# A gated cross-attention and sparse FFN block: the two batches of a pair weighted in turn, with new order tables

## The chip, the cores and the metric

The kernel runs on one core of one Trainium2 chip. The metric is the device time of one execution in microseconds; before the change its median is 637.6 us over 3 runs (637.56 to 638.53).

## The reference, cut to what matters

```python
# x, ctx: (32, 64, 512) float32;  B = 32 batches, C = 64 rows, N = 512
def attention(Q, V, ...):              # Q = layernorm(x), V = ctx
    q = Wq @ Q + bq;  k = Wk @ V + bk  # (B, 32, 512)
    v = Wv @ V + bv                    # (B, 64, 512)
    energy = einsum('bcn,bcm->bnm', q, k)          # 512 x 512 per batch
    out = einsum('bcm,bnm->bcn', v, softmax(energy, axis=-1))
    return gamma * out + V

def ffn(xf, c1_w, c2_w, w1, w2t):      # xf = layernorm(x): 2048 x 512
    inter = xf @ c1_w.T @ c2_w.T       # 2048 x 1792, rank 16
    idx = argmax(inter in blocks of 32) + block start      # 56 per row
    h = relu(einsum('bkm,bm->bk', w1[idx], xf))
    return einsum('bk,bkm->bm', h, w2t[idx])

x = x + tanh(g_xattn) * attention(layernorm(x), ctx)
x = x + tanh(g_ffn) * ffn(layernorm(x))
```

The gather of the FFN is not done as a gather: the kernel computes all 1792 products and masks those that the argmax did not pick.

## The kernel before, in words

**Units.** Two batches make a pair of 128 rows (16 pairs), two pairs a tile of 256 tokens (8 tiles). Every product that must be exact to float32 is made of a high and a low half in a narrower type, so there are three matmuls where one would do, or two where one factor's low half is enough.

**A pair, attention.** SP loads x and ctx (`load`). ACT makes the high half of ctx, POOL the low half (`ctx_high`, `ctx_low`); DVE and POOL make the layer norm's numbers (`stats`, `stats_sum`, `power`), ACT applies them (`xn`, `xn_high`), POOL makes the low half (`xn_low`). PE projects (`proj_q`, `proj_k`, `proj_v`), ACT and DVE take the results out of PSUM (`q_high`, `q_low`, `k_high`, `k_low`, `v_scale`, `v_high`, `v_low`). The energies come in four pieces of 128 x 1024, two for each batch: `energy` (PE), `energy_max` (DVE), `energy_exp` and `p_high` (ACT), `p_low` (DVE). SP's DMA transposes turn each piece's high and low half (`turn_high`, `turn_low`) into `pt`, and v into `vt` (`turn_v`). `pt` has TSLOTS slots, each for the two pieces of one batch.

**The weighting.** `weigh_high(p, b)` has 8 matmuls (L943, L944: v's high and low half against the probabilities' high half), `weigh_low(p, b)` 4 (L952). All contract over 128 rows and have 64 columns of weights, a batch's 64 channels: batch 0 writes partitions 0 to 63 of the PSUM tile `psA`, batch 1 partitions 64 to 127. DVE multiplies by the reciprocal sums (`normed`, the instruction "att") and adds (`residual`).

**A pair, FFN.** DVE and POOL: a second layer norm (`res_stats`, `res_sum`, `res_power`); ACT `y`, `y_high`; POOL `y_low`; SP `turn_x2` (x<-yh). PE `rank` (L964 to L966), DVE `rank_split` (ts), then four times PE `mask` (L975) and DVE `pick` (bmax, eq), then SP `turn_mask`.

**A tile.** PE `up` (L990, L993 to L995: 182 matmuls with 256 moving columns), ACT `relu`, DVE `h_low`, PE `down` (L1009 to L1011: 84 matmuls with 512 moving columns), DVE `store`, SP `send`.

**Weights, once.** `load_weights`, `w1_scale`, `w1_high`, `w1_low`, `turn_w1`, `w2_max`, `w2_high`, `w2_low`, and for c1 and c2 `c1_scale`, `c1_turn`, `c1_high`, `c1_low`, `c2_high`, `c2_low`. `c2_low` has two parts of 32 rows by 1792 columns on POOL (L475).

**The order.** There is no scheduler. Each engine walks one list, `plan()`, sorted by a number called a beat, and issues those entries that are its own; so every engine's order is fixed by the tables PAIR_ITEMS, TILE_ITEMS and WEIGHT_ITEMS plus the offsets PAIR_AT and TILE_AT. Every entry waits for its own semaphores, and all that stands behind it on its engine waits too. Beats are order only; nothing waits for a time.

`s_pv` counts the finished `weigh_low`, two for each pair; `turn_v`, `turn_p` and `normed` wait for it. `all_made` stands in the list at beat 46.7, in pair 0's time, and lets PE wait for both c1 and c2.

Of the kernel before, what the change touches and what calls it, by code (L numbers as in the profile page):

```python
# [5 lines left out]
F32 = mybir.dt.float32  # L6
# [5 lines left out]
ALU = mybir.AluOpType  # L12
# [14 lines left out]
NC = N // P  # L27
# [13 lines left out]
TSLOTS = 2  # L41
# [3 lines left out]
PAIR_ITEMS = [(-29.9, "load"), (-22.7, "ctx_high"), (-15.5, "ctx_low"), (-13, "power"), (-10, "stats"),  # L45
              (-8.1, "stats_sum"), (-7.8, "z_ctx"), (-6.9, "xn_low"), (-5.1, "xn"), (-2.9, "z_add"),
              (-2.8, "xn_high"), (-1.1, "proj_q"), (0.4, "proj_k"), (1, "q_high"), (1.6, "k_high"), (2.2, "q_low"),
              (2.9, "k_low"), (3.6, "proj_v"), (3.8, "energy", 0), (5.2, "turn_high", 0), (5.3, "v_scale"),
              (5.5, "energy_max", 0), (5.9, "v_low"), (6.1, "energy", 1), (10.1, "v_high"),
              (10.9, "energy_exp", 0), (11.2, "energy_max", 1), (11.3, "turn_v"), (11.4, "p_high", 0),  # L50
              (12.6, "p_low", 0), (12.7, "turn_low", 0), (13.2, "energy", 2), (16, "energy_exp", 1),
              (18.2, "energy_max", 2), (19.1, "turn_high", 1), (19.3, "p_high", 1), (20.3, "turn_low", 1),
              (20.4, "energy", 3), (21.4, "p_low", 1), (21.9, "energy_exp", 2), (22.2, "energy_max", 3),
              (22.7, "p_high", 2), (23.6, "turn_high", 2), (23.7, "p_low", 2), (24.2, "weigh_high", 0),
              (25.7, "energy_exp", 3), (26, "p_high", 3), (26.3, "recip"), (27.9, "p_low", 3),
              (27.9, "turn_low", 2), (28.7, "recip_out"), (28.9, "turn_high", 3), (29.5, "turn_low", 3),
              (29.8, "weigh_low", 0), (29.9, "recip_in"), (32.5, "weigh_high", 1), (32.5, "weigh_low", 1),
              (36.1, "normed"), (37.1, "residual"), (37.9, "res_stats"), (38.1, "res_sum"), (39.6, "res_power"),
              (39.7, "y_high"), (41.7, "y_low"), (43.1, "y"), (44, "turn_x2"), (50.6, "rank"),
              (50.8, "rank_split"), (51.4, "mask", 0), (52.1, "pick", 0), (53, "mask", 1), (54.8, "pick", 1),  # L60
              (55.2, "mask", 2), (57, "pick", 2), (58.4, "mask", 3), (59.6, "pick", 3), (60, "turn_mask")]
# [24 lines left out]
WEIGHT_ITEMS = [(-35.4, "load_weights", 6), (-28.5, "turn_w1", 0), (-23.7, "more_casts"), (-11.9, "w1_high", 0),
# [45 lines left out]
def build(nc, x, ctx, w1, w2, wq, wk, wv, bq, bk, bv, c1, c2, scal, ident, tie, out):  # L132
    with ExitStack() as es:
# [364 lines left out]
        def _(eng):  # L498
# [16 lines left out]
            def all_made():  # L515
                eng.wait_ge(s_split, NSPLIT)
# [548 lines left out]
```

## Time and profile before

| | |
|---|---|
| median of 3 runs | 637.6 us (637.56 to 638.53) |
| the profiled execution | 637.15 us |
| its span, first to last instruction | 635.2 us |
| busy: PE, DVE, ACT, POOL | 522.8, 477.3, 339.9, 217.8 us |
| weight loads on PE's own queue | 318.3 us |
| mean granted TensorE clock | 0.957 |

Busy time is the union of an engine's instructions. Matmuls overlap in the records: the mean duration of one is its latency, and what it takes of the engine is the distance between two starts. A wait in the profile is idle time of an engine, put down to the engine whose semaphore came last.

### The profile page before, as it was taken

How to read it: one execution, taken by the hardware profiler on the slowest of the kernel's cores; microseconds unless marked ns; L12 is line 12 of the kernel's file. 1: busy time of each engine (PE TensorE's matmuls, PEld its weight loads, DVE VectorE, ACT ScalarE, POOL GpSimd, SP SyncE). 2: the span in 40 equal slices, each digit the busy share in tenths (PEclk: the TensorE clock that was granted, in tenths of full speed). 3: DMA queues.
4: the chain of work that ended last, by engine and by line, in shares of the span. 5: the costliest groups of instructions: out<-in, count | busy, mean ns of one | idle time of the engine just before them, and what ended most of it. 6: DMA issues, size and time to landing. Idle time of an engine off the chain costs nothing.

```text
span 635.2 us, 9249 instructions
## 1 busy us (share of the span) xinstructions
PE 522.8 (82%) x3092; PEld 318.3 (50%) x3092; DVE 477.3 (75%) x710; ACT 339.9 (54%) x584; POOL 217.8 (34%) x183
## 2 busy tenths in 40 slices
PE   0013534647999999999999999999999999999997
PEld 0011212324764576457644864486447644764673
DVE  3799885979788878888888888888888788763210
ACT  0426738584857485748564757575746574520110
POOL 2271317593607060606161515152524252101000
PEclk9997585959999999999999999999999999999999
DMA  8648996794837583658465855575576556741100
GB/s 261 147 99 175 280 227 147 136 209 86 142 79 156 109 151 75 137 120 142 96 126 121 136 113 114 134 135 113 92 156 127 122 99 115 131 84 33 32 1 34
DMA packets 220095, 79.34 MB, mean 125 GB/s; under 512 B 205584, under 2 KB 206224, under 8 KB 220048
## 3 DMA queue, kind: packets, MB, share of 16 engines
q1 hardware_dynamic: 220048, 78.75, 59.0%
q8 instruction: 25, 0.41, 0.3%
q14 instruction: 22, 0.18, 0.1%
HBM read 25.17 MB, written 4.26 MB: 46 GB/s over the span
## 4 chain that ended last, share of the span: by engine, by line
PE 61%; DVE 9%; POOL 4%; DMA 3%; issue 2%; DVEq 0%; POOLq 0%; SPq 0%
PE psF L993 8%; PE psF L994 7%; PE psF L995 7%; PE psF L1009 5%; PE psF L1011 4%; PE psF L1010 4%; PE psA L952 4%; PE psA L943 4%; DMA x<-yh 3%; PE psA L944 3%; POOL cs L436 3%; PE ring L927 3%; PE psM L975 3%; PE psF L990 2%; DVE ph L744 2%
## 5 line engine op out<-in xcount | busy, mean ns | idle before, releaser
L993 PE MATMUL psF<-x,w1s 128*128 128x256 f16 x448 | 122.5, 273 | 0.0
L994 PE MATMUL psF<-x,w1s 128*128 128x256 f16 x448 | 122.1, 273 | 0.0
L995 PE MATMUL psF<-x,w1s 128*128 128x256 f16 x448 | 122.1, 273 | 0.0
L460 POOL TENSOR_TENSOR rrstd<-rrstd,half 128x1 f32<-128x1 f32 x16 | 8.9, 554 | 243.8 <-DVE rrstd L776 235.8
L744 DVE SCALAR_TENSOR_TENSOR ph<-pe,ph 128x1024 f16<-128x1024 f32 x64 | 88.3, 1380 | 5.1 <-ACT ph L582 4.1
L571 ACT ACTIVATE pe<-ring,nmax 128x512 f32<-128x512 f32 x128 | 86.3, 679 | 5.6 <-DVE nmax L734 5.2
L1009 PE MATMUL psF<-w2h,hh 128*128 128x512 f16 x224 | 85.8, 383 | 0.0
L1010 PE MATMUL psF<-w2h,hl 128*128 128x512 f16 x224 | 84.9, 379 | 0.0
L1011 PE MATMUL psF<-w2l,hh 128*128 128x512 f16 x224 | 84.9, 379 | 0.0
L734 DVE TENSOR_REDUCE nmax<-ring 128x2 f32<-128x1024 f32 x64 | 78.0, 1218 | 4.2 <-PE ring L927 3.8
L927 PE MATMUL ring<-ks,qs 128*128 128x512 f32 x128 | 49.9, 472 | 28.8 <-ACT pe L571 19.9
L582 ACT ACTIVATE ph<-pe 128x1024 f16<-128x1024 f32 x64 | 67.5, 1055 | 1.5
L444 POOL TENSOR_TENSOR xs<-xn,xs 64x512 fp32r<-64x512 f32 x32 | 52.0, 1626 | 45.7 <-ACT xs L538 44.3
L611 ACT ACTIVATE hh<-psF 128x512 f16<-128x512 f32 x56 | 33.2, 592 | 60.9 <-PE psF L995 60.7
L436 POOL TENSOR_TENSOR cs<-ct,cs 64x512 fp32r<-64x512 f32 x32 | 54.7, 1709 | 25.2 <-ACT cs L525 22.8
L943 PE MATMUL psA<-pt,vt 128*64 128x512 f16 x128 | 52.0, 406 | 6.7 <-DMA pt<-ph 6.7
L853 DVE SCALAR_TENSOR_TENSOR hl<-psF,hh 128x512 f16<-128x512 f32 x56 | 38.4, 687 | 23.1 <-ACT hh L611 21.7
L796 DVE TENSOR_REDUCE bmax<-psM 128x16 f32<-128x512 f32 x64 | 39.9, 624 | 17.3 <-PE psM L975 15.7
L944 PE MATMUL psA<-pt,vt 128*64 128x512 f16 x128 | 51.3, 401 | 0.0
L993 PEld LDWEIGHTS psF<-x,w1s 128*128 128x128 f16 x448 | 43.9, 98 | 14.2 <-issue 9.3
L803 DVE TENSOR_TENSOR eq<-psM,bmax 128x496 fp8e4<-128x496 f32 x64 | 39.2, 613 | 9.7 <-DVE bmax L796 2.4
L995 PEld LDWEIGHTS psF<-x,w1s 128*128 128x128 f16 x448 | 43.8, 98 | 5.0
(115 smaller groups left out, 977.7 us busy)
## 6 DMA issues: line engine op xcount, KB each, us to landing
stage<-in_w SPq DMA_DIRECT2D x42, 256.0 KB, 3.1
ct<-in_ctx SPq DMA_DIRECT2D x16, 256.0 KB, 3.4
xt<-in_x SPq DMA_DIRECT2D x16, 256.0 KB, 3.1
rows<-spare SPq DMA_DIRECT2D x32, 128.0 KB, 2.9
out<-res SPq DMA_DIRECT2D x16, 256.0 KB, 2.4
pt<-ph SPq DMA_TRANSPOSE x128, 3.3
hl<-in_c SPq DMA_DIRECT2D x1, 896.0 KB, 5.1
hh<-in_c SPq DMA_DIRECT2D x1, 256.0 KB, 5.6
```

Source lines behind the costliest of these rows:

```text
L436: eng.tensor_tensor(cs[lo, b, :], ct[hi, j, :], cs[hi, b, :].bitcast(F32), ALU.subtract).then_inc(s_clo, 1)
L571: act(pe[:, n % ESLOTS, k, :], bank(7 * p + 3 + i)[:, k, :], ACT.Exp, bias=nmax[:, n % 4, k:k + 1], accum_out=ssum[:, p % 4, col:col + 1]) ...
L734: eng.tensor_reduce(nmax[:, n % 4, :], bank(7 * p + 3 + i)[:, :, :], AX_X, ALU.max, negate=True).then_inc(s_emax, 1)
L744: eng.scalar_tensor_tensor(out=ph[:, n % HSLOTS, 1, :, :], in0=pe[:, n % ESLOTS, :, :], scalar=PSC, in1=ph[:, n % HSLOTS, 0, :, :], op0=AL ...
L943: mm(psA[part, :], vt[:, p % 2, c, part], moving(s, 0, c), start=(c == 0), stop=False)
L944: mm(psA[part, :], vt[:, p % 2, NC + c, part], moving(s, 0, c), start=False, stop=False)
L993: mm(o, w1s[:, 0, c, cols], xh, start=False, stop=False)
L994: mm(o, w1s[:, 1, c, cols], xh, start=False, stop=False)
L995: last = mm(o, w1s[:, 0, c, cols], xl, start=False, stop=(c == NC - 1))
L1009: mm(o, hh[:, u, cols], w2h[:, u, :], start=(u == 0), stop=False)
L1010: mm(o, hl[:, u, cols], w2h[:, u, :], start=False, stop=False)
L1011: last = mm(o, hh[:, u, cols], w2l[:, u, :], start=False, stop=(u == NU - 1))
```

## The change

1. `weigh_high(p)` and `weigh_low(p)` now do both batches of a pair. Their inner loop alternates the batch from matmul to matmul, so neighbouring matmuls have different weights, different moving data and different halves of `psA`'s partitions. The number of matmuls is the same. Each call waits for all four transposed pieces of its kind.
2. `s_pv` counts one for each pair. TSLOTS is 3, with the waits on `s_pv` rewritten for it.
3. `c2_low` moves from POOL to DVE. `all_made` is gone; PE waits for c2 at the first `mask`.
4. All tables are replaced. There are four tables for pairs (pair 0, pair 1, pairs 2 to 14, pair 15) and three for tiles (tile 0, tiles 1 to 6, tile 7). Six entries `load_weights` that did nothing (42 to 47) are dropped.

```diff
-TSLOTS = 2
+TSLOTS = 3
...
-TILE_AT = [125.5, 180.7, 236.1, 291.7, 346.9, 403, 458.3, 522.6]
+PAIR_TABLES = [PAIR_FIRST] + [PAIR_SECOND] + [PAIR_ITEMS] * 13 + [PAIR_LAST]
+TILE_TABLES = [TILE_FIRST] + [TILE_ITEMS] * 6 + [TILE_LAST]
+TILE_AT = [138.95, 202.17, 262.21, 322.39, 382.73, 442.68, 503.28, 841.38]
...
             def turn_v(p):
-                wait(eng, s_pv, 2 * (p - 1))
+                wait(eng, s_pv, p - 1)
...
             def turn_p(p, i, lo, s_made, s_turned):
-                wait(eng, s_pv, s - TSLOTS + 1)
+                wait(eng, s_pv, (s - TSLOTS) // 2 + 1)
...
# DVE, and no more on POOL
+            def c2_low(r):
+                eng.wait_ge(s_c2hi, 1)
+                part = slice(r, r + 32)
+                low(c2s[part, :], c2raw[part, :], c2s[part, :].bitcast(F32)).then_inc(s_c2lo, 1)
...
             def normed(p):
-                eng.wait_ge(s_pv, 2 * (p + 1))
+                eng.wait_ge(s_pv, p + 1)
...
# PE
-            def all_made():
-                eng.wait_ge(s_split, NSPLIT)
-                eng.wait_ge(s_c2lo, 2)
...
-            def weigh_high(p, b):
-                s = 2 * p + b
-                part = slice(b * C, (b + 1) * C)
-                if b == 0:
-                    eng.wait_ge(s_vt[p % 2], 16 * (p // 2 + 1))
-                    wait(eng, s_att, p)
-                for h in range(NH):
-                    eng.wait_ge(s_pth[s % TSLOTS][h], 16 * (s // TSLOTS + 1))
+            def weigh_high(p):
+                eng.wait_ge(s_vt[p % 2], 16 * (p // 2 + 1))
+                wait(eng, s_att, p)
+                for s in (2 * p, 2 * p + 1):
+                    for h in range(NH):
+                        eng.wait_ge(s_pth[s % TSLOTS][h], 16 * (s // TSLOTS + 1))
                 for c in range(NC):
-                    mm(psA[part, :], vt[:, p % 2, c, part], moving(s, 0, c), start=(c == 0), stop=False)
-                    mm(psA[part, :], vt[:, p % 2, NC + c, part], moving(s, 0, c), start=False, stop=False)
+                    for k in range(2):
+                        for b in range(2):
+                            part = slice(b * C, (b + 1) * C)
+                            mm(psA[part, :], vt[:, p % 2, k * NC + c, part], moving(2 * p + b, 0, c),
+                               start=(c == 0 and k == 0), stop=False)
-            def weigh_low(p, b):
+            def weigh_low(p):
+                for s in (2 * p, 2 * p + 1):
+                    for h in range(NH):
+                        eng.wait_ge(s_ptl[s % TSLOTS][h], 16 * (s // TSLOTS + 1))
                 for c in range(NC):
-                    last = mm(psA[part, :], vt[:, p % 2, c, part], moving(s, 1, c), start=False, stop=(c == NC - 1))
+                    for b in range(2):
+                        part = slice(b * C, (b + 1) * C)
+                        last = mm(psA[part, :], vt[:, p % 2, c, part], moving(2 * p + b, 1, c), start=False, stop=(c == NC - 1))
                 last.then_inc(s_pv, 1)
...
             def mask(p, c):
+                if p == 0 and c == 0:
+                    eng.wait_ge(s_c2lo, 2)
```

**How the instructions move: PE at pair 8's weighting.** psA<-pt,vt are the weighting matmuls, psM<-c2s,ts is pair 7's last mask, ring<-cs is pair 9's proj_v, ring<-ks,qs an energy. Before, from weigh_low of batch 0 on:

```order
L952 MATMUL psA<-pt,vt 64x512 x4
L975 MATMUL psM<-c2s,ts 128x256
L1009 MATMUL psF<-w2h,hh 128x512
L1010 MATMUL psF<-w2h,hl 128x512
L1011 MATMUL psF<-w2l,hh 128x512
L914 MATMUL ring<-cs,wvh 128x512
L915 MATMUL ring<-cs,wvl 128x512
L914 MATMUL ring<-cs,wvh 128x512
L915 MATMUL ring<-cs,wvl 128x512
L927 MATMUL ring<-ks,qs 128x512 x2
```

Batch 1's 8 high and 4 low matmuls follow after three more of a down. After the change:

```order
L1035 MATMUL psA<-pt,vt 64x512 x16
L1070 MATMUL psM<-c2s,ts 128x256
L1005 MATMUL ring<-cs,wvh 128x512
L1006 MATMUL ring<-cs,wvl 128x512
L1005 MATMUL ring<-cs,wvh 128x512
L1006 MATMUL ring<-cs,wvl 128x512
L1045 MATMUL psA<-pt,vt 64x512 x8
L1018 MATMUL ring<-ks,qs 128x512 x2
L1104 MATMUL psF<-w2h,hh 128x512
```

All 16 high matmuls of both batches now stand ahead of the last mask and of proj_v, and all 8 low ones behind them.

**PE at the start.** psM<-idf,hh is c1_turn, ring<-cs,wk* proj_k, ring<-xs proj_q. Before:

```order
L881 MATMUL psM<-idf,hh 128x128 x4
L894 MATMUL ring<-xs,wqh 128x512
L895 MATMUL ring<-xs,wql 128x512
L894 MATMUL ring<-xs,wqh 128x512
L895 MATMUL ring<-xs,wql 128x512
L903 MATMUL ring<-cs,wkh 128x512
L904 MATMUL ring<-cs,wkl 128x512
```

After:

```order
L994 MATMUL ring<-cs,wkh 128x512
L995 MATMUL ring<-cs,wkl 128x512
L994 MATMUL ring<-cs,wkh 128x512
L995 MATMUL ring<-cs,wkl 128x512
L985 MATMUL ring<-xs,wqh 128x512
L986 MATMUL ring<-xs,wql 128x512
L985 MATMUL ring<-xs,wqh 128x512
L986 MATMUL ring<-xs,wql 128x512
L1018 MATMUL ring<-ks,qs 128x512 x2
```

c1_turn has gone behind pair 1's projections, and pair 0's projections and first energy open the list.

**DVE near its start, after the change.** rmax, rexp, rscale and rinv are a w1_scale, w<-stage a w1_low, ks<-ring pair 0's k_low:

```order
L732 TENSOR_SCALAR rinv<-rexp 128x2
L911 SCALAR_TENSOR_TENSOR w<-stage,rscale,w 128x512
L804 SCALAR_TENSOR_TENSOR ks<-ring,bkc,ks 32x1024
L911 SCALAR_TENSOR_TENSOR w<-stage,rscale,w 128x512
L723 TENSOR_REDUCE rmax<-stage 128x2
```

k_low has moved in between the first two w1_low; it was row 63 of DVE's list, after q_low and eight w1_low, and is row 30 now.

## Rows read from the trace of the kernel before

**Rows 1.** The page, parts 1 and 2: busy times, and tenths in 40 slices

```profile
PE 522.8 (82%) x3092; PEld 318.3 (50%) x3092; DVE 477.3 (75%) x710; ACT 339.9 (54%) x584; POOL 217.8 (34%) x183
...
PE   0013534647999999999999999999999999999997
...
DVE  3799885979788878888888888888888788763210
```

**Rows 2.** Busy time by stretch, from start to first up, to tile 7

```profile
core 0: us, PE busy (x) PEld busy (x) DVE busy (x) ACT busy (x) POOL busy (x), PEclk, DMA share, GB/s
...
13.00:155.40 142.40, 56.36 (x184) 28.32 (x184) 119.58 (x184) 82.60 (x137) 69.28 (x51) 0.81 0.75 174
155.40:593.00 437.60, 428.31 (x2643) 264.06 (x2642) 349.13 (x509) 251.67 (x439) 145.25 (x126) 1.00 0.59 116
```

**Rows 3.** Whom PE waited for, 155 us to the end: us, times, longest

```profile
PE psM L964 <- DMA x<-yh: 3.5, 5, 1.0
PE psM L975 <- DVE eq L803: 2.7, 7, 1.0
PE psM L975 <- DVE ts L785: 1.9, 10, 0.2
```

**Rows 4.** Busy time by stretch (columns as in rows 2): one period

```profile
254.00:318.00 64.00, 62.76 (x386) 38.80 (x384) 53.00 (x77) 39.59 (x69) 23.86 (x20) 1.00 0.63 123
```

**Rows 5.** Whom DVE waited for, 190 to 552 us

```profile
DVE ts L782 <- PE psM L966: 14.5, 11, 1.7
DVE bmax L796 <- PE psM L975: 8.1, 13, 0.9
```

**Rows 6.** PE in order of time: start us, duration us, instruction

```profile
308.75 0.27 PE L995 MATMUL psF<-x,w1s 128*128 128x256 f16 x1
308.95 1.05 PE L952 MATMUL psA<-pt,vt 128*64 128x512 f16 x4
309.94 0.28 PE L993 MATMUL psF<-x,w1s 128*128 128x256 f16 x1
...
314.75 0.38 PE L943 MATMUL psA<-pt,vt 128*64 128x512 f16 x1
314.97 0.38 PE L944 MATMUL psA<-pt,vt 128*64 128x512 f16 x1
...
344.76 0.40 PE L943 MATMUL psA<-pt,vt 128*64 128x512 f16 x1
```

**Rows 7.** Weighting groups on PE, 155.4 to 593 us

```profile
L943 PE MATMUL psA<-pt,vt 128*64 128x512 f16 x104 | 40.0, 385 | 0.0
```

**Rows 8.** DMA issues, and SP's queue near 336 us

```profile
pt<-ph SPq DMA_TRANSPOSE x128, 3.3
...
335.87 3.53 SPq L364 DMA_TRANSPOSE pt<-ph  x2
```

**Rows 9.** Whom DVE waited for, start to 155.4 us, one row of it

```profile
DVE ts L782 <- PE psM L966: 5.0, 2, 2.5
```

**Rows 10.** DVE, then POOL, in order of time at the start

```profile
19.66 0.17 DVE L634 TENSOR_SCALAR rmax<-rmax 128x2 f32<-128x2 f32 x1
...
32.62 3.70 DVE L634 TENSOR_SCALAR rmax<-rmax 128x2 f32<-128x2 f32 x1
...
40.78 4.18 DVE L678 TENSOR_SCALAR hh<-hh,rscale 128x512 f32<-128x512 f32 x1
...
32.33 3.96 POOL L475 TENSOR_TENSOR c2s<-hl,c2s 32x1792 fp32r<-32x1792 f32 x1
```

**Rows 11.** DVE: the low half of q in order of time

```profile
49.08 1.28 DVE L701 SCALAR_TENSOR_TENSOR qs<-ring,bqc,qs 32x1024 fp32r<-32x1024 f32 x1 [0.79 <-ACT qs L551]
```

**Rows 12.** PE's first instruction in order of time

```profile
45.11 1.08 PE L881 MATMUL psM<-idf,hh 128*128 128x128 f32 x4 [45.11 <-DVE hh L678]
```

**Rows 13.** Weight loads by group: weighting and rank

```profile
L943 PEld LDWEIGHTS psA<-pt,vt 128*64 128x64 f16 x128 | 14.6, 114 | 29.5 <-issue 20.3
...
L964 PEld LDWEIGHTS psM<-x,c1h 128*128 128x128 f16 x64 | 6.6, 103 | 18.8 <-DMA x<-yh 12.3 <-issue 6.3
```

More of the change, by code:

```diff
@@ L40 @@
 HSLOTS = 2
-TSLOTS = 2
+TSLOTS = 3
 RES = 6
[L45 to L61, printed above, removed]
@@ new lines @@
+PAIR_ITEMS = [(-23.18, "load"), (-20.18, "ctx_high"), (-18.47, "ctx_low"), (-17.4, "stats"), (-13.44, "stats_sum"),
+              (-11.65, "power"), (-8.53, "xn"), (-7.26, "xn_high"), (-6.56, "xn_low"), (-1.81, "proj_q"),
+              (-1.73, "z_ctx"), (-1.08, "z_add"), (0.55, "q_high"), (0.71, "proj_k"), (2.19, "k_high"),
+              (2.41, "q_low"), (3.08, "proj_v"), (3.22, "k_low"), (4.23, "v_scale"), (4.71, "energy", 0),
+              (5.49, "v_high"), (5.88, "energy_max", 0), (8.47, "energy_exp", 0), (8.56, "p_high", 0),
+              (9.48, "v_low"), (11.92, "energy", 1), (12.2, "turn_v"), (12.33, "energy", 2),
+              (13.25, "energy_max", 1), (13.34, "p_low", 0), (14.36, "turn_high", 0), (15.26, "turn_low", 0),
+              (15.66, "energy_max", 2), (15.97, "energy_exp", 1), (16.12, "p_high", 1), (16.18, "energy", 3),
+              (17.13, "p_low", 1), (18.37, "energy_exp", 2), (19.21, "energy_max", 3), (19.45, "p_high", 2),
+              (19.96, "p_low", 2), (23.42, "energy_exp", 3), (23.57, "turn_high", 1), (26.74, "turn_low", 1),
+              (26.89, "turn_high", 2), (27.02, "recip"), (27.51, "turn_low", 2), (27.72, "p_high", 3),
+              (27.79, "turn_high", 3), (28.03, "p_low", 3), (31.23, "recip_out"), (31.64, "turn_low", 3),
+              (32.3, "weigh_high"), (32.92, "recip_in"), (33.9, "weigh_low"), (34.6, "normed"),
+              (36.57, "residual"), (37.78, "res_stats"), (39.07, "res_power"), (39.23, "res_sum"),
+              (42.29, "y_high"), (42.96, "y"), (44.01, "y_low"), (48.54, "turn_x2"), (50.76, "rank"),
+              (50.83, "rank_split"), (52.82, "mask", 0), (55.91, "pick", 0), (56.27, "mask", 1),
+              (57.47, "pick", 1), (59.07, "mask", 2), (61.4, "pick", 2), (62.78, "mask", 3), (63.73, "pick", 3),
+              (67.2, "turn_mask")]
@@ new lines @@
+PAIR_LAST = [(-31.32, "load"), (-16.74, "ctx_high"), (-14.06, "stats"), (-13.58, "ctx_low"), (-10.8, "stats_sum"),
+             (-7.68, "power"), (-4.96, "xn"), (-4.27, "xn_high"), (-1.37, "z_ctx"), (-1.32, "xn_low"),
+             (0.46, "proj_q"), (2.12, "q_high"), (4.33, "proj_k"), (5.21, "q_low"), (5.42, "k_high"),
+             (5.53, "z_add"), (6.47, "k_low"), (6.83, "proj_v"), (7.28, "v_scale"), (7.4, "energy", 0),
+             (7.73, "v_high"), (8.99, "energy_max", 0), (9.56, "energy_exp", 0), (13.6, "p_high", 0),
+             (14.73, "v_low"), (16.7, "energy", 1), (18.82, "energy_max", 1), (18.97, "energy", 2),
+             (19.67, "energy_exp", 1), (19.8, "p_high", 1), (20.07, "turn_high", 0), (20.13, "p_low", 0),
+             (20.3, "energy_max", 2), (21.08, "energy", 3), (21.68, "res_power"), (21.87, "energy_exp", 2),
+             (22.4, "p_high", 2), (22.42, "p_low", 1), (23.26, "turn_v"), (23.74, "energy_max", 3),
+             (23.97, "turn_low", 0), (25.37, "turn_high", 1), (27.33, "turn_high", 2), (27.38, "energy_exp", 3),
+             (27.65, "p_low", 2), (28.96, "recip"), (29.48, "turn_low", 1), (29.96, "recip_out"),
+             (31.97, "turn_low", 2), (32.15, "p_high", 3), (33.73, "p_low", 3), (34.39, "turn_high", 3),
+             (35.42, "recip_in"), (37.25, "weigh_high"), (37.3, "turn_low", 3), (37.33, "weigh_low"), (37.38, "y"),
+             (40.58, "y_high"), (43.1, "normed"), (44.57, "residual"), (44.63, "y_low"), (45.53, "res_stats"),
+             (46.58, "turn_x2"), (47.13, "res_sum"), (50.99, "rank"), (52.45, "rank_split"), (52.53, "mask", 0),
+             (54.8, "pick", 0), (55.92, "mask", 1), (57.24, "pick", 1), (59.17, "mask", 2), (59.56, "pick", 2),
+             (62.27, "mask", 3), (74.73, "pick", 3), (85.28, "turn_mask")]
@@ L124, in plan @@
 def plan():
     out = [(beat, name, *part) for beat, name, *part in WEIGHT_ITEMS]
-    out += [(beat + PAIR_AT[p], name, p, *part) for p in range(PAIRS) for beat, name, *part in PAIR_ITEMS]
-    out += [(beat + TILE_AT[t], name, t, *part) for t in range(TILES) for beat, name, *part in TILE_ITEMS]
+    out += [(beat + PAIR_AT[p], name, p, *part) for p in range(PAIRS) for beat, name, *part in PAIR_TABLES[p]]
+    out += [(beat + TILE_AT[t], name, t, *part) for t in range(TILES) for beat, name, *part in TILE_TABLES[t]]
@@ L469, in y_low @@
                 eng.wait_ge(s_ylo, p + 1)
-            def c2_low(r):
-                eng.wait_ge(s_c2hi, 1)
-                part = slice(r, r + 32)
-                eng.tensor_tensor(c2s[part, :], c2raw[part, :], c2s[part, :].bitcast(F32), ALU.subtract).then_inc(s_c2lo, 1)
-                eng.wait_ge(s_c2lo, (32, 96).index(r) + 1)
             def w2_all():
@@ L493, in _ @@
             walk({"power": power, "ctx_low": ctx_low, "xn_low": xn_low, "z_add": z_add, "res_power": res_power,
[L494 removed]
+                  "y_low": y_low, "w2_all": w2_all, "w2_low": w2_low})
         @block.scalar
@@ L1013, in down @@
                     last.then_inc(s_dps, 1)
-            walk({"setup": setup, "c1_turn": c1_turn, "all_made": all_made, "proj_q": proj_q, "proj_k": proj_k,
+            walk({"setup": setup, "c1_turn": c1_turn, "proj_q": proj_q, "proj_k": proj_k,
                   "proj_v": proj_v, "energy": energy, "weigh_high": weigh_high, "weigh_low": weigh_low, "rank": rank,
```

116 lines of the change are left out of this document (87 added, 29 removed), and 79 rows, old and new, of tables (TILE_FIRST, TILE_ITEMS, TILE_LAST, WEIGHT_ITEMS).

## The prediction

> **What bounds the kernel now.** I read the page's busy shares and slices first, then a table of stretches, then who waits for whom, then single matmuls. The page gives PE 82% and DVE 75% of the span, which names nobody; the slices do [rows 1]: PE is nearly empty for the first eight or nine slices and at nine tenths or more in all later ones, while DVE stands at 7 to 9 in nearly all up to slice 36. So there are two kernels in one. The table [rows 2] has them apart: from 13 to 155.4 us (155.45 is where the first matmul of tile 0 starts) PE is busy 56 of 142 us and DVE 120; from 155.4 to 593 us (593 is where the last tile, tile 7, starts) PE is busy 428 of 437.6 us and DVE 349. The tail of 42 us is tile 7 alone.
>
> In the long stretch PE is the bound. From 155 us to the end PE waits for others 10.7 us in all, in five kinds of wait of which [rows 3] show the three that recur. One period of it, a tile and two pairs, takes some 64.2 us; of a window of 64 us [rows 4] PE is busy in 62.8, DVE in 53.0, ACT in 39.6, POOL in 23.9, DMA 0.63. DVE's idle time there is waiting for PE: from 190 to 552 us its waits add up to 49.7 us (ten kinds of wait, the largest two in [rows 5]), or 8.8 us per period. With 53.0 busy and 8.8 waiting, 2.4 us are left for the gaps between its 77 or so instructions. I call 53.0 + 2.4 = 55.4 us DVE's own length of a period.
>
> **Part 1: the weighting.** A pair has 24 weighting matmuls, 16 high and 8 low, each 128 rows by 64 columns with 512 moving columns, now all of batch 0 and then all of batch 1. Their mean of 380 to 400 ns is a latency: within a group the starts stand 0.216 us apart (314.75 and 314.97 in [rows 6]). Half of the array's columns idle in each. A group also costs something at its two edges: the four of L952 at 308.95 come 0.20 after the preceding start where 0.11 is the rule of that neighbour, and the next instruction starts 0.99 later where 4 x 0.216 is 0.86 [rows 6]. That is 0.09 + 0.13 = 0.22 us per group. Three groups per pair stand apart now (high 0, low 0, high 1 with low 1).
>
> The change sends batch 0 to columns 0 to 63 and batch 1 to columns 64 to 127 in turn. No two neighbouring matmuls of the kernel before write different column halves, so the trace can't show what such neighbours do. The bounds from its rows are 0.216 us for two (they run side by side, each on its half, at the measured pace) and 0.432 us for two (one after the other, as now). I take 0.216, since every row that I have of the PE shows starts set by the moving columns alone, and the two halves share neither weights nor output partitions. The Trainium skill, TensorEngine Tiling (Array Packing), "Key Properties" and "Theoretical Speedup", says that different tiles can run weight loads and matmuls in parallel, and gives up to 2x for a dimension of at most 64; no row before shows it.
>
> Pairs 3 to 15 are weighted after 155.4 us: 13 x 24 = 312 matmuls (3 groups of 104 [rows 7]), 67.4 us, of which half, **33.7 us**, would go. Groups fall from three to two per pair, since the high and the low parts of both batches are one call each: 13 x 0.22 = **2.9 us**.
>
> The new waits: weigh_high now waits for both batches' high transposes, and it stands ahead of mask 3 and proj_v where high 1 stood behind them, so those two, and DVE's last pick and v_scale behind them, queue up if it waits. Now the last two transposes of a pair are issued from 335.87 to 339.40 [rows 8], the later lands 3.3 us after its issue, near 341 to 342, and high 1 starts at 344.76 [rows 6]: 3 us of cover. The new place is about one mask, one projection and a pick earlier, some 2 us. Bounds: nothing, or 3.3 us for each pair if the cover is gone. I take 0.3 us for each of 13 pairs, near the lower end because cover is left: **+3.9 us**. For weigh_low the cover is longer (q_low, and PE's proj_v behind it). The third slot only takes away waits of SP's transposes for s_pv, none of which is among SP's listed waits; zero.
>
> **Part 2: who takes the time up.** PE's period falls by 48 x 0.108 = 5.2 and 2 x 0.22 = 0.4 to 58.6 us. DVE's own length is 55.4. So DVE could wait for only 3.2 us of the present 8.8. Those waits are round trips (rank to rank_split and mask to pick, four times a pair [rows 5], and weigh_low to normed), which a faster PE shortens only in part. Bounds: DVE gets rid of 5.6 us of them, which costs nothing, or keeps all 8.8, and then the period stays 64.2. I take nearer the lower end, with 4.0 us kept (the new order puts h_low, p_low or q_low between picks): a period of 59.4, so 0.8 us given back in each of six periods (155 to 541 us), **+5 us**.
>
> **Part 3: the start.** From 13 to 155.4 us DVE is the bound: 119.6 busy, 18.4 us of waits (the largest 5.0 for the two ranks [rows 9], then 4.3, 3.4, 2.6, 2.2, 0.5 and 0.4) and 4.4 of gaps. The rows of both orders up to the first up are the same work, with two differences. First, c2_low: POOL's two take 3.96 us each, from 32.33 and 40.72 on, and DVE has a tiny instruction of 3.70 us (0.17 at 19.66) and one of 4.18 us that begin and end with them [rows 10]; DVE stood still for POOL, about 3.5 us each time, 7.0 in all. On DVE itself they cost, by the 1.28 us of a 32-row instruction with 1024 columns [rows 11], 1.28 x 1.75 = 2.2 us each, 4.5 in all. Net **-2.5 us**. Second, pair 0 no longer stands behind c1_turn, for which PE waited 45.1 us [rows 12]; its projections come first and its chain runs beside w1's loads, and DVE's waits can shrink. Bounds: none of 18.4 goes, or all that are not round trips with PE or ACT of a later pair, about 10. I take **-5.5**. A new wait is put in DVE's way early: k_low of pair 0 stands third from the front of the w1 work, behind two w1_scale and one w1_low, and all other w1 work stands behind it. It needs ctx_high, ctx_low, proj_k and k_high, some 1.3 + 2.7 + 1.7 + 1.1 us from about 7 us on, near 15 us, which is when the w1_scale ahead of it are at work; a microsecond, in the 5.5.
>
> **Sum.** 33.7 + 2.9 - 3.9 - 5 + 2.5 + 5.5 = 35.7 us off the profiled execution's own 637.15 us (its span is 635.2; the 2 us around it stay): 601.5. The median shown is 637.6, so 602 us. Tile 7's tail stays at 42 us (182 + 84 matmuls that the change doesn't touch).
>
> **The rivals.**
> - *They don't run side by side.* Then two matmuls still take 0.432 us and PE saves only the 2.9 us of edges; with the start's 8 us the time is 626. For it: no row shows an overlap. The Trainium skill, TensorE: Matmul & The Clock Gate, Part 3, says that a weight load overlaps running matmuls only where the row group differs, and here it never does. The rows disagree with it in this very stream: each weighting matmul has a load of 114 ns, the rank matmuls one of 103 ns [rows 13], and the starts stand 216 and 56 ns apart all the same. By that rule each two would pay two loads, 0.23 us, above their 0.216, some 2 us more than one after the other: 628. Chance 0.10.
> - *DVE becomes the bound.* It keeps its 8.8 us of waits or adds to them, since two engines that are both over 90% busy and run fixed orders stop each other. Six periods then give nothing, only one pair more (2.8 us) and the start (8 us) do: 626; with half of the waits kept, 612. For it: DVE at 53.0 + 2.4 of 58.6. Against: the waits are PE's lateness, and PE gets faster. Chance 0.10.
> - *Slower: each change of columns costs an edge.* If going from one half to the other costs what going into a group costs, 0.09 to 0.11 us, and nothing overlaps, 312 of them cost 28 to 34 us against 10.9 gained: 655 to 660. It decides from 0.035 us per matmul on (10.9 / 312). Against: the edge in [rows 6] lies between full-width and half-width instructions, and here the width stays. Chance 0.05.
> - *The new tables stall.* One wrong order at the start or in the repeated table, say SP's turn_x2 ahead of five transposes of probabilities, so that weigh_high waits its full 3.3 us, costs 13 x 3.3 = 43 us where I have 3.9: 640. Chance 0.02.
>
> **Numbers.** My forecast (side by side, most of it landing) has 0.73. Its own range goes from 586 (nothing given back, start 14 us shorter: 33.7 + 2.9 + 14 = 50.6) to 612 (5 us back for the waits, 12 for DVE, start 8 us shorter). To hold 8 in 10 I take in the better half of the DVE case as well: 586 to 621. Some 0.2% is what a measurement here can tell from no change, 1.3 us. The first case, the first rival and the DVE case are all faster: 0.93 less a little for their ends, 0.92; within 0.2%, 0.02; slower 0.06.
>
> **What would show it.** In the profile after: L1035 and L1045 with two starts per 0.216 us, so a group of 16 over in about 1.8 us, and PE's busy time down by some 30 us; DVE's att (normed) of every second pair 59 to 61 us apart where it is 64; DVE at 90% from slice 10 on; the first up near 147 us; no DVE instruction of 4 us near the start. Starts of 0.216 for each single matmul would prove me wrong at the main term, a period above 62 at the second, a first up after 155 us at the third.

## The result, and the profile after

| | before | after |
|---|---|---|
| median, 4 runs each on one chip | 637.99 us | 576.93 us (576.36 to 581.48) |
| ratio of the two, 95% interval | | 0.9058 [0.9011, 0.9105] |
| the profiled execution, its span | 637.15, 635.2 us | 576.5, 574.7 us |
| start, to the first up of tile 0 | 155.45 us | 141.75 us |
| long stretch, to the first up of tile 7 | 438.2 us | 391.4 us |
| tail | 41.6 us | 41.6 us |

61 us less, where 36 were forecast; 576.9 lies below the range (586 to 621). Of the 60.5 us of span, 13.7 lie in the start (forecast 8) and 46.8 in the stretch (forecast 27.7).

The page after, parts 1 and 2 (busy times; tenths in 40 slices), against [rows 1]:

```profile
PE 477.7 (83%) x3092; PEld 305.7 (53%) x3092; DVE 469.6 (82%) x712; ACT 340.3 (59%) x584; POOL 198.1 (34%) x181
...
PE   1220442647999999999999999999999999999997
...
DVE  3999889888999999899989899999898989864211
```

PE lost 45 us of busy time. The table of stretches, against [rows 2] and [rows 4] (start, stretch, one period):

```profile
core 0: us, PE busy (x) PEld busy (x) DVE busy (x) ACT busy (x) POOL busy (x), PEclk, DMA share, GB/s
13.00:141.70 128.70, 48.90 (x179) 27.85 (x178) 115.88 (x180) 77.62 (x127) 58.51 (x45) 0.83 0.85 188
141.70:533.10 391.40, 388.91 (x2644) 250.72 (x2645) 343.65 (x513) 254.92 (x445) 132.97 (x126) 1.00 0.68 131
253.57:310.70 57.13, 57.09 (x388) 36.73 (x388) 51.92 (x79) 39.80 (x69) 21.19 (x20) 1.00 0.67 129
```

A period (from one att of DVE to the second after it) is 57.1 us, where it was 64.4; PE is busy in 57.09 of it. Whom PE waited for in the long stretch, against [rows 3]:

```profile
PE psM L1057 <- DMA x<-yh: 1.4, 4, 0.5
PE psF L1085 <- issue: 1.1, 1, 1.1
PE psM L1070 <- DVE ts L881: 0.4, 2, 0.2
```

No wait for pt is among them. The weighting of pair 8 on PE in order of time (start, duration), against [rows 6]:

```profile
306.00 1.92 PE L1035 MATMUL psA<-pt,vt 128*64 128x512 f16 x16
307.85 0.38 PE L1070 MATMUL psM<-c2s,ts 128*128 128x256 f32 x1
...
309.08 1.05 PE L1045 MATMUL psA<-pt,vt 128*64 128x512 f16 x8
310.06 0.50 PE L1018 MATMUL ring<-ks,qs 128*128 128x512 f32 x1
```

The group of 16 matmuls holds PE for 1.85 us (306.00 to 307.85) and the group of 8 for 0.98, edge included: two matmuls per 0.216 us. Each of them still lasts 0.38 us in the records, as before; the latency did not change, the distance of starts did.

Whom DVE waited for in that same period of 57.13 us, against [rows 5]:

```profile
DVE nmax L830 <- PE ring L1018: 1.3, 2, 1.1
DVE bmax L892 <- PE psM L1070: 1.0, 3, 0.5
DVE rmv L870 <- DVE rstat L863: 0.5, 1, 0.5
DVE ts L878 <- PE psM L1059: 0.4, 2, 0.3
DVE eq L899 <- DVE bmax L892: 0.3, 2, 0.2
```

3.5 us in all. In a period of before (252.70 to 317.11) it was 8.5, of which

```profile
DVE ts L782 <- PE psM L966: 3.0, 2, 1.7
DVE att L755 <- PE psA L952: 1.3, 2, 0.9
DVE vsc L718 <- PE ring L915: 1.3, 2, 0.7
```

### The profile page after: what moved, and what is told of

It reads as the page before. It is cut to its first block, busy times and chain, and to the rows that moved or that the text cites. A ratio compares the mean times of both kernels' runs of the same rounds, so it can differ in the third digit from the quotient of the medians.

```text
span 574.7 us, 9242 instructions
## 1 busy us (share of the span) xinstructions
PE 477.7 (83%) x3092; PEld 305.7 (53%) x3092; DVE 469.6 (82%) x712; ACT 340.3 (59%) x584; POOL 198.1 (34%) x181
## 4 chain that ended last, share of the span: by engine, by line
PE 66%; DMA 3%; DVE 3%; issue 1%; SPq 1%; POOL 0%; DVEq 0%; POOLq 0%
PE psF L1088 8%; PE psF L1090 7%; PE psF L1089 7%; PE psF L1104 7%; PE psF L1106 7%; PE psF L1105 7%; PE psA L1035 4%; PE ring L1018 3%; DMA x<-yh 3%; PE psM L1070 2%; PE psA L1045 2%; PE psF L1085 2%; DVE ph L840 1%; PE ring L985 1%; PE ring L1005 1%
## 5 line engine op out<-in xcount | busy, mean ns | idle before, releaser
L1018 PE MATMUL ring<-ks,qs 128*128 128x512 f32 x128 | 48.0, 474 | 43.4 <-ACT pe L662 23.9
L545 POOL TENSOR_TENSOR xs<-xn,xs 64x512 fp32r<-64x512 f32 x32 | 43.1, 1346 | 49.7 <-ACT xs L629 48.4
L537 POOL TENSOR_TENSOR cs<-ct,cs 64x512 fp32r<-64x512 f32 x32 | 45.4, 1420 | 29.3 <-ACT cs L616 27.7
L1018 PEld LDWEIGHTS ring<-ks,qs 128*128 128x128 f32 x128 | 23.1, 205 | 55.0 <-ACT pe L662 25.3
L1088 PEld LDWEIGHTS psF<-x,w1s 128*128 128x128 f16 x448 | 43.8, 98 | 13.5 <-issue 6.5
L1089 PEld LDWEIGHTS psF<-x,w1s 128*128 128x128 f16 x448 | 43.9, 98 | 5.6
L1090 PEld LDWEIGHTS psF<-x,w1s 128*128 128x128 f16 x448 | 43.8, 98 | 5.1
```

The lines of the kernel that those rows point to most:

```text
L537: eng.tensor_tensor(cs[lo, b, :], ct[hi, j, :], cs[hi, b, :].bitcast(F32), ALU.subtract).then_inc(s_clo, 1)
L1018: last = mm(bank(r)[:, k, :], qs[:, p % 2, b, n:n + P], ks[:, p % 2, b, :], start=True, stop=True)
L1088: mm(o, w1s[:, 0, c, cols], xh, start=False, stop=False)
L1089: mm(o, w1s[:, 1, c, cols], xh, start=False, stop=False)
L1090: last = mm(o, w1s[:, 0, c, cols], xl, start=False, stop=(c == NC - 1))
```

## The experiments

**Set one: how the matmuls share their time.** Two kernels change only the order inside a weighting call, and one the slots.

*e1_batchwise*: all of batch 0, then all of batch 1.

```diff
-                for c in range(NC):
-                    for k in range(2):
-                        for b in range(2):
+                for b in range(2):
+                    for c in range(NC):
+                        for k in range(2):
```

> The changed kernel, but within each weighting call all matmuls of batch 0 stand before those of batch 1 (order tables, slots, groups per pair all stay). Theory: TensorE sets the period, and two neighbouring matmuls on different column halves share their time (0.216 us for two). Then 12 x 0.216 = 2.6 us per pair come back, less at most one overlap where batch 0 meets batch 1 in each of the two calls (2 x 0.216): 2.2 to 2.6 us x 13 pairs = 28 to 34 us, 605 to 611 us, and PE's waits stay as few as in the changed kernel (about 3 us in the long stretch), because the tables took them away. Rival A: the waits went because TensorE's work around them became shorter, so they come back with it: 612 to 618 us. Rival B: VectorE is nearly the bound in the changed kernel and takes part of it: under 600 us.

Measured: 588.47 us, 0.9218 [0.9190, 0.9247]. Only 11.5 us came back, where the theory had 28 to 34. The time lies in the range of rival B, but not for its reason: VectorE takes nothing up (PE is idle for 1.8 us of the long stretch); the weighting itself takes less than the theory had. The same place in its order of time:

```profile
285.28 2.81 PE L1035 MATMUL psA<-pt,vt 128*64 128x512 f16 x16
288.02 0.39 PE L1070 MATMUL psM<-c2s,ts 128*128 128x256 f32 x1
...
289.27 1.06 PE L1045 MATMUL psA<-pt,vt 128*64 128x512 f16 x8
290.26 0.28 PE L1085 MATMUL psF<-eqt,tieb 128*128 128x256 fp8e4 x1
```

The 16 take 2.74 us: more than 1.85, less than the 16 x 0.216 = 3.46 of no sharing. The 8 (four and four) take 0.99, as when they alternate. The difference per pair is 0.89, and 13 x 0.89 = 11.6 us is about the whole result. So four of one batch followed by four of the other share fully, and eight and eight share about half. Pieces of 0.01 us of the same group (the number in brackets is how many weighting matmuls are in flight in the piece) show where:

```profile
286.16:286.17 0.01, 0.01 (x1) 1.00 0.00 0
286.17:286.18 0.01, 0.01 (x3) 1.00 0.58 205
286.42:286.43 0.01, 0.01 (x4) 1.00 0.53 205
```

A single chain has at most two in flight at one moment (0.38 us long, 0.216 apart); at 286.42 there are four, as two chains. Two matmuls start between 286.17 and 286.18: the fifth of the first chain and the first of a second chain. The rows do not name the batch, but each chain has eight, so the second is batch 1's, and it starts while three of batch 0 have yet to start.

*e6_by_four*: four and four, and again, in the high call, and two and two in the low one (`for b, c in ((0, 0), (0, 1), (1, 0), (1, 1), (0, 2), ...)` in both calls).

> The changed kernel, but the 16 high matmuls go in fours (4 of batch 0, 4 of batch 1, and again) and the 8 low ones in twos. Theory (matmuls are taken in program order, and one can only share its time with its direct neighbour on the other column half): an overlap at each change of half, 3 + 3 per pair, so (16 - 3) + (8 - 3) = 18 units of 0.216 us in place of 12: +1.3 us per pair, 13 x 1.3 = +17 us: 592 to 595 us. Rival A (matmuls queue for each column half apart, some deep, so runs of four or two still fill both halves): 577 to 580 us. Rival B (only strict alternation shares): 24 units, +34 us: 609 to 611 us.

Measured: 577.81 us, 0.9047 [0.9017, 0.9078], as the changed kernel. Rival A holds: strict alternation is not what makes the gain. In all these orders a matmul of batch 1 shared its time with one of batch 0 up to four places ahead of it.

*e5_two_slots*: `TSLOTS = 2`.

> The changed kernel with two slots for the turned probabilities in place of three. Theory (no transpose was waiting for a slot): no change within 0.3%, 576 to 578 us. Rival (the third slot is what lets the transposes of the next pair start before weigh_low, and gave the weighting its cover): weigh_high of each pair waits up to 3.3 us for pt, 13 x 1 to 3.3 us: 590 to 620 us.

Measured: 577.08 us, 0.9034 [0.9007, 0.9062]. In these tables the third slot does nothing.

**Set two: alternation without the new tables.** *e2_old_tables* is the kernel before with one `weigh_high` and one `weigh_low` per pair, and three slots:

```diff
-(24.2, "weigh_high", 0),
-(29.8, "weigh_low", 0),
-(32.5, "weigh_high", 1), (32.5, "weigh_low", 1),
+(32.5, "weigh_high"), (32.5, "weigh_low"),
```

> The kernel before with its own order tables, its start and c2_low on GpSimd, but with one weigh_high and one weigh_low per pair that alternate the batches (both at the beat of the old second half), and three slots. Theory (TensorE is the bound, VectorE's waits shrink by themselves, the waits of TensorE for yh, eq and ts belong to the old tables): 638 less 36.6 = 601 to 603 us, period 58.5 to 59, PE's waits in the stretch still 9 to 10 us, first up still at 155 us. Rival A (VectorE keeps its 8.8 us of waits in the old order and becomes the bound, as my rival before the result had it): 612 to 626 us, PE's waits grow to 20 us and more. Rival B (alternation alone takes PE's waits away as well): 593 to 596 us, period 57.2.

Measured: 621.25 us, 0.9712 [0.9654, 0.9769]. The weighting fell as it should (from 73.2 to 35.3 us of starts in the long stretch), yet the kernel gained 17.7 us, not 36: in the range of rival A (612 to 626). From 187 to 528 us PE waited 16.9 us for eq in 11 waits. One of them, in order of time on PE and then on DVE:

```profile
263.95 0.51 PE L977 MATMUL psM<-c2s,ts 128*128 128x512 f32 x1 [0.19 <-DVE ts L785]
264.29 0.39 PE L1011 MATMUL psF<-w2h,hh 128*128 128x512 f16 x1
...
267.28 0.79 PE L977 MATMUL psM<-c2s,ts 128*128 128x512 f32 x1 [2.17 <-DVE eq L803]
267.88 0.65 PE L1011 MATMUL psF<-w2h,hh 128*128 128x512 f16 x1
268.32 0.63 PE L1012 MATMUL psF<-w2h,hl 128*128 128x512 f16 x1
```

```profile
263.92 1.73 DVE L744 SCALAR_TENSOR_TENSOR ph<-pe,ph 128x1024 f16<-128x1024 f32 x1
265.69 0.69 DVE L796 TENSOR_REDUCE bmax<-psM 128x16 f32<-128x512 f32 x1
266.55 0.68 DVE L803 TENSOR_TENSOR eq<-psM,bmax 128x496 fp8e4<-128x496 f32 x1 [0.17 <-DVE bmax L796]
```

Mask 1 stands behind mask 0 and three down. It needs pick 0, and DVE has a p_low of 1.73 us ahead of that. In the kernel before the same DVE rows stand there (p_low 1.74 us, then pick 0), but eight weighting matmuls of batch 0 lay between the two masks, of which the last is the first row here, and PE waited 0.34 us:

```profile
269.50 0.38 PE L944 MATMUL psA<-pt,vt 128*64 128x512 f16 x1
270.22 0.49 PE L975 MATMUL psM<-c2s,ts 128*128 128x512 f32 x1 [0.34 <-DVE eq L803]
```

The old calls were filling. Taken away, they leave a wait of 2.17 us, and this one costs a second time, as the granted clock (the 1.00, 0.81, 0.50, 0.93 behind the busy times) shows:

```profile
262.00:265.00 3.00, 2.54 (x19) 1.00 1.06 233
265.00:268.00 3.00, 0.83 (x3) 0.81 1.00 244
268.00:270.00 2.00, 2.00 (x6) 0.50 1.11 220
270.00:272.00 2.00, 2.00 (x10) 0.93 0.41 79
```

After the wait PE runs at 1.2 GHz for some 3 us: the down matmuls start 0.43 us apart instead of 0.216 (267.88, 268.32 above). By these rows 0.19 x 3 + 0.50 x 2 + 0.07 x 2 = 1.7 us of full clock are missing. It does not follow every such wait: of the five waits of over 2 us in the long stretch of e2, four have it, and of the five in that of c7 (below, up to 2.41 us) two. So the low clock is some 7 us of e2's loss at most, and idle time, 17 us more of it than before in the long stretch, is the larger part.

**Set three: on a common base.** From here on the 190 DMA transposes are plain DMA copies between the same tiles, so attention and FFN work on other numbers; each kernel is read against the two bases. (The line numbers of these kernels are two higher or so.)

> The kernel before with its 190 DMA transposes replaced by plain DMA copies between the same tiles, of the same size and in the same place of SyncE's order; so what is turned in the original is not turned here, and attention and FFN work on other numbers. It is the base for the kernels that share this replacement. Theory (TensorE waits for no transpose but yh, 3.5 us in all, and the order decides): 634 to 638 us, first up at 155, period 64. Rival (the transposes load the DMA queues, so the start and the waits shorten without them): below 625 us.

> The changed kernel with the same replacement (plain copies in place of the DMA transposes). Theory: 575 to 577 us, as with the transposes, since TensorE waits 1.4 us for them in the long stretch. Rival (transposes hold up the start or the tail): below 570 us.

> The old tables with the alternating weighting, with the same replacement. Theory: 618 to 621 us, with some 17 us of waits of TensorE for eq in five periods, as with the transposes: they are waits for VectorE's order (p_low stands ahead of pick 0) and no transpose is in them. Rival (late transposes make VectorE or TensorE late and the eq waits follow from it): 600 to 610 us.

Measured: c0_before 637.85 us, 0.9994 [0.9979, 1.0008]; c0_after 572.58, 0.8975 [0.8953, 0.8998]; c7_old_tables 622.54, 0.9768 [0.9719, 0.9816]. Before and c7 are what they were with transposes. The changed kernel takes 4 us less than with them, between its theory and its rival; why was not tried. From 188 to 500 us PE waits 15.8 us for eq in c7, in 10 waits. So these waits are not for transposes, nor do they follow from late ones.

*c2_one_half*: the changed kernel with all weighting matmuls but the last of a pair on one column half (`psA[0:C, :]` in place of `psA[part, :]`; batch 1's sums land in batch 0's place).

> c0_after (572.6 us) with all weighting matmuls but the last of a pair written to the same column half (partitions 0 to 63), so that no two can share their time; order and number stay (batch 1's sums land in batch 0's place: the output is another one). Theory (the gain of alternation in these tables is all the overlap, and TensorE is the bound): 24 x 0.216 = 5.2 us per pair instead of 2.6: 13 x 2.5 = 32 us more, 603 to 607 us, period 62, so that the new tables alone would have been worth about 31 to 35 us. Rival (these tables hide part of it behind VectorE's slack): under 600 us.

Measured: 608.31 us, 0.9531 [0.9497, 0.9565]. That is 35.7 us above c0_after (theory 32), and 29.5 below c0_before with hardly any sharing. The profiled runs in parts, in us. "Weighting" adds up, over the 312 weighting matmuls of the stretch, the time from each start to PE's next start; "rest" is the rest of PE's busy time.

| | first up | long stretch | weighting | rest | PE idle | span |
|---|---|---|---|---|---|---|
| before | 155.45 | 438.2 | 73.2 | 355.1 | 9.9 | 635.2 |
| after | 141.75 | 391.4 | 37.0 | 351.9 | 2.5 | 574.7 |
| c0_before | 156.05 | 437.8 | 73.8 | 354.4 | 9.7 | 635.5 |
| c2_one_half: all but the sharing | 143.60 | 420.9 | 67.5 | 351.5 | 1.9 | 606.1 |
| c0_after | 140.50 | 391.0 | 36.7 | 351.9 | 2.5 | 573.1 |
| e2_old_tables: sharing, old tables (with transposes) | 156.24 | 424.6 | 35.3 | 362.4 | 26.9 | 622.4 |
| c7_old_tables: the same with copies | 154.36 | 420.8 | 35.3 | 359.0 | 26.5 | 616.7 |

Sharing is worth 29.9 us of the stretch in the new tables. In the old ones sharing together with the joined calls that it needs is worth 13.6 us (e2, the slowest of its four runs) to 17 us (c7, the fastest of its four, which go from 618.6 to 626.0). The new tables are worth 16.9 us of the stretch without sharing and 30 to 33 with it. A kernel with the old tables and joined calls, but without sharing, was not run; so how the loss divides between the two is not shown.

*c1_old_tables_filled*: c7 with `(53, "mask", 1)` at 55.1 and `(55.2, "mask", 2)` at 56.9.

> The last kernel with two numbers changed: mask 1 from beat 53 to 55.1 and mask 2 from 55.2 to 56.9, so that proj_q and more of up or down stand between masks 0 and 1. Theory: in the old order weigh_high of batch 0 stood between mask 0 and mask 1 and gave VectorE time for p_low and pick 0; joining the calls took it away, TensorE waited up to 2.2 us for eq and ran the next microseconds at a lower granted clock. With other work put there the waits for eq fall below 5 us in the long stretch and the time to 601 to 608 us. Rival A (VectorE as a whole is the bound in the old order): the wait moves to another place (att, ts, mask 2 or 3), 612 to 620 us. Rival B: the filling delays pick 1 and the later ones, and VectorE's p_low behind them delays the probabilities: over 621 us.

Measured: 638.95 us, 1.0000 [0.9984, 1.0017]: all is lost, as in rival B. Whom PE and then DVE waited for, 188 to 500 us:

```profile
PE psF L994 <- DVE hl L855: 5.7, 7, 1.0
PE ring L896 <- POOL xs L446: 5.5, 6, 1.3
PE psM L979 <- DVE eq L805: 5.2, 6, 1.0
PE ring L916 <- DVE qs L703: 4.2, 9, 1.0
...
DVE bmax L798 <- PE psM L979: 21.4, 11, 3.1
```

The waits for eq fell from 15.8 to 5.2 us as expected, but now DVE waits 21.4 us for the late masks, all its work behind them is late, and PE meets that at the next up (hl), at proj_q (xs) and at proj_v (qs). Filling a wait of one engine made a wait of the other.

*c8_pick_first*: c7 with `p_low 2` moved from beat 23.7 to 24.9, behind pick 0.

> c7_old_tables (old tables, alternating weighting, copies in place of the transposes; 622.5 us) with one entry moved on VectorE: p_low of piece 2 stands behind pick 0 of the pair before instead of ahead of it. Theory (TensorE waits at mask 1 because VectorE does a p_low of 1.2 to 1.7 us between rank_split and pick 0, now that no weigh_high fills the time): the waits for eq fall from 15.8 us per five periods to under 9, TensorE keeps its full clock there, and the time is 606 to 614 us. Rival (VectorE is the bound of this order, so any wait taken away here comes back elsewhere, as when the masks were put later): 619 us or more.

Measured: 618.62 us, 0.9682 [0.9651, 0.9713], some 4 us less than c7, whose own four runs lie 7 us apart, and at the edge of the rival's range. The waits for eq fell to 6.5 us, and 3.8 us of new ones for hl came:

```profile
PE psM L979 <- DVE eq L805: 6.5, 11, 1.0
PE psF L994 <- DVE hl L855: 3.8, 4, 1.2
...
DVE ts L784 <- PE psM L970: 12.5, 10, 1.7
```

DVE's 12.5 us for ts stay, about 1.3 us for each rank, since nothing stands on it between the rank and rank_split. In the new tables the p_low stands ahead of rank_split, and the wait is 0.2. The granted clock is 1.00 over c8's long stretch, and still only 4 us came back. Neither the later masks nor the later p_low free the old order by themselves.

*c5_one_group*: c0_after with `weigh_high` right ahead of `weigh_low` (beat 32.3 to 33.89), so that the 24 matmuls make one group.

> c0_after (572.6 us) with weigh_high of pairs 2 to 14 put right ahead of weigh_low, so mask 3 and proj_v stand ahead of both and the 24 weighting matmuls are one group. Theory (a group costs 0.22 us at its edges, and all else is covered): 12 x 0.22 = 2.6 us less, 569.5 to 571 us. Rival A (weigh_high was the filling ahead of mask 3, which now comes while VectorE is at pick 2): TensorE waits for eq at mask 3, up to 1 us a pair: 575 to 590 us.

Measured: 588.24 us, 0.9204 [0.9173, 0.9236], 15.7 us more. Rival A is right in kind and wrong in place: not mask 3 waits but proj_v, for which the buffer must be free of q_low, 9.7 us in 11 waits from 188 to 500 us:

```profile
PE ring L1007 <- DVE qs L799: 9.7, 11, 1.4
```

**Set four: the start.**

*c3_c2_on_dve* is c0_before with `c2_low` on DVE; *c4_c1_late_c2_on_dve* has c1_turn, c1_high and c1_low at beats 46.2 to 46.4 as well; *c10_after_c2_on_pool* is c0_after with `c2_low` back on POOL.

> c0_before (637.9 us, first up at 156.05) with c2_low on VectorE and nothing else. Theory (VectorE pays 2.0 and 2.6 us and no longer stands still for 3.5 us twice): first up 2 to 3 us earlier, 635 to 636 us, and so about half of what c4_c1_late_c2_on_dve gained. Rival (pair 0 is held by GpSimd's xs, so GpSimd's freed 8 us count as well): first up 5 us or more earlier, and c1's move is worth nothing.

> c0_before (637.9 us) with the two edits of the start that my prediction named: c1_turn, c1_high and c1_low at beats 46.2, 46.3, 46.4, so that pair 0's projections no longer stand behind c1_turn on TensorE, and c2_low on VectorE. Theory (they are what the start gained, and add up): first up 7 to 9 us earlier than 156, 629 to 631 us. Rival (most of the start's 13.7 us is the fine order of the new tables for pairs 0 and 1, since VectorE's order holds pair 0): first up 0 to 4 us earlier, 634 to 638 us.

> c0_after (572.6 us, first up at 140.5) with c2_low back on GpSimd. Theory (VectorE bounds the start and stands still beside GpSimd's long instructions): first up 2 to 3 us later, 575 to 576 us. Rival (the new tables leave VectorE room there): within 0.7 us of c0_after.

Measured: c3 634.49 us, 0.9948 [0.9929, 0.9966]; c4 634.55, 0.9934 [0.9913, 0.9955]; c10 577.78, 0.9059 [0.9041, 0.9078]. So c2_low on DVE is worth 3.4 us in the old tables and 5.2 in the new, a little more than each theory had, and c4's theory (629 to 631) falls; its time is that of its rival. The later c1_turn is worth nothing that can be told: c4's profiled run, the fastest of its ten, has a first up 2.5 us earlier than c3's, but the medians are equal. It was measured only together with c2_low. In c4 PE's first instruction comes at 38.93 us, where c0_before has 44.91 and c3 already 40.08, and it waited for the next in line:

```profile
PE ring L894 <- POOL xs L446: 38.9, 1, 38.9
```

*c9_w2_high_first*: c4 with w2_high 1 and 2 (beats 70.4, 74.9) at 69.45 and 69.47, so that DVE's wait of 4.3 us for w2h at 94.4 goes.

> c4_c1_late_c2_on_dve (634.6 us, its profiled run 631.4, first up at 150.35) with w2_high 1 and 2 of ScalarE moved from beats 70.4 and 74.9 to 69.45 and 69.47, ahead of pair 0's y_high, which waits 4.65 us for GpSimd's rrstd. Theory (the start is VectorE's own list, so each wait in it is worth its length): VectorE's 4.3 us of waiting for w2h at 94.4 goes, first up 3 to 4.5 us earlier (146 to 147), the whole 630 to 632 us. Rival (a later wait of VectorE, for rank 0's result, takes it up): first up within 1 us of 150.35, 634 to 636 us.

Measured: 635.12 us, 0.9950 [0.9933, 0.9966], no gain: the rival. The wait of 4.3 us is gone, and DVE waits longer for pair 0's rank instead, 6.02 us where it was 2.70 in c4:

```profile
103.19 0.35 DVE L782 TENSOR_SCALAR ts<-psM,rinv 128x128 fp32r<-128x128 f32 x1 [6.02 <-PE psM L966]
```

## Why the prediction failed, by its own steps

**Side by side, -33.7: right.** c2_one_half gives 29.9 us in the stretch, and it leaves one matmul of each pair sharing, which is 13 x 0.216 = 2.8 us more: 32.7. (The 35.7 us between the medians has pairs 0 to 2 in it as well.) With the edges, starts of the weighting in the stretch went from 73.2 to 37.0 us, 36.2 less where 33.7 + 2.9 were forecast. The rule cited from the Trainium skill, TensorE: Matmul & The Clock Gate, Part 3, by which no weight load could overlap here, falls: with it the rival of 626 to 628 us. The "up to 2x" of the Trainium skill, TensorEngine Tiling (Array Packing), "Theoretical Speedup", is what the trace shows: 0.108 us per matmul where it was 0.216.

The stretch lost 19.1 us more than forecast. Three steps failed there, and their sizes add up to it: 3.9 + 5 + 10.6, less the 0.4 by which the starts fell short.

**The new waits for transposes, +3.9: nothing.** PE has no wait for pt in the stretch.

**DVE takes 5 us back: it took none.** The waits that I let DVE keep, 4.0 us a period, were right (3.5 measured), but I set them on 55.4 us of its own length. A period of before was 53.3 busy and some 2.6 of gaps; after, it is 51.92 busy, 3.5 of waits and 1.7 of gaps, 57.1 us, and PE is busy in all of it. DVE does not do less work: over the long stretch its instructions' durations add up to 363.4 us before and 363.5 after. But busy time is a union, records of neighbouring instructions overlap a little, and with fewer waits between them more do: the union is 349.1 us before and 343.6 after. So DVE's own length, read off a stretch with waits in it, was too long.

**PE's floor of 58.6 us a period: too high; 10.6 us in the stretch.** It took all but the weighting as fixed. But PE's idle time fell from 9.9 to 2.5 us, 7.4 less: 1.2 us of waits per period, [rows 3], for yh, eq and ts, of which 1.8 us are left in the whole stretch. The rest of its busy time fell by 3.2 us; why is not shown. This and the steps above are one mistake: I priced the new tables as if they carried the old order's waits along, and added new ones. c2_one_half shows what the tables do alone, 16.9 us less of the stretch, where I had 2.9 of edges less 8.9 of new costs.

**My rival, DVE becomes the bound: something like it exists, in the old tables.** e2, c7 and c8 lie at 619 to 623 us, between its 612 and 626. Neither engine is the bound there by itself: in c7 DVE waits 6.4 us of each period of 61.4, and PE is idle for 26.5 us of the stretch, mostly for DVE's eq. They stop each other, as the rival had it. I took the tables for a side matter, and they decide which of the two cases holds.

**The start, -8: 13.7.** c2_low was priced at 2.5 and is worth 3.4 to 5.2. The step that failed is the other one, 5.5 us for pair 0 no longer behind c1_turn. In the old order c4 takes that away and gains nothing beyond c3: PE's first instruction then waits for POOL's xs, and comes only 1.2 us earlier. The rest, 13.7 less 5.2, is left to the order of pairs 0 and 1 on all engines, under which energy 0 of pair 0 starts at 26.8 us instead of 52.2. That was seen only as a whole; c9 shows that one wait taken out of the old order is not worth its length. Which of the new entries matter stays open.

**Tail:** unchanged, as forecast.

## What to carry to other kernels

In this stream two matmuls of 64 output columns on different halves of the array cost what one does, and they need not alternate: four places apart was near enough, eight was not. Before joining or moving a block of matmuls, look at what stands on either side of it and who works meanwhile; in the old order a third of the weighting was the only filling between two masks, and with it moved half of the gain did not come. A wait that is short in the profile of before is not a constant to be kept when a whole order is replaced, and taking one wait out of a fixed order of coupled engines mostly moves it.

## What the hardware did that I had not expected

- **Matmuls start out of program order.** In e1_batchwise the ninth matmul of the group starts at 286.18 us with the fifth, ahead of the sixth to eighth, and both chains run 0.216 us apart. The Trainium skill, TensorE: Matmul & The Clock Gate, Part 3, "The mechanism", has matmuls start strictly in program order; this trace differs: two chains are in flight (x4 above), and e6_by_four at 577.81 us could not keep the full gain otherwise. The reach seen is four matmuls. c2_one_half has it in a row that can be told apart. There the last matmul of each low call is the only one on the other half and the one that raises s_pv. In all 16 pairs it starts with the fourth of its call, ahead of three that stand before it in the program (for pair 8 at 324.99 us, the three at 325.20, 325.42 and 325.63).
- **The semaphore still comes in program order.** That last matmul's update of s_pv comes only when the other three are over: at 326.04 us, 1.04 us after its start, where it is 0.40 in c0_after. The same holds in all 16 pairs, and att, which waits for it, starts right behind:

```profile
326.06 1.06 DVE L853 TENSOR_TENSOR att<-psA,rows 128x512 f32<-128x512 f32 x1 [0.50 <-PE psA L1048]
```

So one semaphore on the last matmul of a call was enough here, though the starts change places.

- **A wait of 2.17 us on PE was followed by half clock for some 3 us** (0.50 granted from 268 to 270 us in e2_old_tables), but only six of the ten waits of over 2 us in e2 and c7 were. In the changed kernel the clock is 1.00 over the whole stretch.
- **DVE stood still beside c2_low on POOL, whichever of its instructions it was at.** [rows 10] had it with two others. In c10_after_c2_on_pool c2_low runs on POOL at other times, and now it is a w1_low, otherwise 0.74 us long:

```profile
43.70 0.74 DVE L914 SCALAR_TENSOR_TENSOR w<-stage,rscale,w 128x512 f16<-128x512 f32 x1
45.59 3.57 DVE L914 SCALAR_TENSOR_TENSOR w<-stage,rscale,w 128x512 f16<-128x512 f32 x1 [1.15 <-ACT w L700]
...
44.65 3.95 POOL L577 TENSOR_TENSOR c2s<-hl,c2s 32x1792 fp32r<-32x1792 f32 x1
```

In c3_c2_on_dve, with c2_low on DVE (2.02 us each), no instruction of DVE before 150 us takes over 2.4 us.
